# Unit 0's share of the softmax sums moves from GpSimd to TensorE, with x loaded earlier and a new order in four queues

### What is the reference?

```python
h = layernorm(x)
q, k, v = split(h @ W_attn + b_attn)          # 16 heads of 8
q, k = rope(q), rope(k)                       # angles by head index
p = softmax(causal(q @ k.T / sqrt(8)))        # per head, 256 x 256
x = x + (p @ v) @ W_proj + b_proj
h = layernorm(x)
w, i = top_k(h @ Wg + bg, 2); w = softmax(w)
x = x + sum_over_picked(w * (gelu(h @ W1[i] + b1[i]) @ W2[i] + b2[i]))
```

### What does the change do?

Unit 0 is multiplied with ones on TensorE, for all 256 columns, right behind its `value`; the sums over the other units go on in `p_sum`, which now begins at column 32, with unit 1 as the first addend. GpSimd's list of adds is one shorter, and `first_sums` copies from unit 1, so it waits for the exp of unit 1. SyncE issues the load of x at the head of a step, ahead of the copies of the front. In ScalarE's, VectorE's and TensorE's queues some calls change places: `maxima(p + 1, 1, 0, 1)` comes ahead of `second_half`, the gate's matmuls stand further back, `up` 10 and 11 come ahead of `project`, the first two scores and exps of the next pair come earlier. The calls `first_sums(p, 1)` and `outputs(p, 0)` keep their order and place in VectorE's queue.

```diff
@@ -88,12 +88,13 @@
 HIDS = 6
 
 
-KEY_SUMS = [(1, (0, 448), (0, 2), 1), (1, (448, 512), (0, 1), 6), (2, (0, 384), (0, 2), 2),
-            (2, (384, 512), (0, 1), 4), (3, (0, 320), (0, 2), 3), (3, (320, 448), (1, 2), 4),
+
+KEY_SUMS = [(2, (0, 384), (0, 2), 2), (1, (448, 512), (0, 1), 6), (2, (384, 512), (0, 1), 4),
+            (3, (0, 320), (0, 2), 3), (3, (320, 448), (1, 2), 4),
             (3, (448, 512), (1, 2), 6), (4, (0, 192), (0, 2), 5), (4, (192, 256), (0, 2), 7)]
 NKS = len(KEY_SUMS)
 
-KEY_READ = [1, 2, 4, 7, 9]
+KEY_READ = [0, 2, 3, 6, 8]
 
 
 def constants():
@@ -394,21 +395,21 @@
                 sp.dma_start(pair_of(out_pairs, p), acc[:, :, :]).then_inc(stored, 16)
 
             def step(p):
+                if p + 2 < PAIRS:
+                    load_x(p + 2)
                 if p + 1 < PAIRS:
                     front(p + 1)
                 shift(p, 1)
                 if p + 1 < PAIRS:
                     values(p + 1)
-                if p + 2 < PAIRS:
-                    load_x(p + 2)
                 if p + 1 < PAIRS:
                     shift(p + 1, 0)
                 if p:
                     store(p - 1)
 
+            load_x(1)
             front(0)
             values(0)
-            load_x(1)
             shift(0, 0)
             for p in range(PAIRS):
                 step(p)
@@ -463,7 +464,7 @@
                     total = p_sum[:, b, :, KB * j:T].rearrange("p (r g) q -> p r g q", r=NR)[:, :, g0:g1, :]
                     if n == 0:
                         reuse(pool, sums_ps, 2 * p + b - 1)
-                        sofar = probs[:, 0, :, :].rearrange("p r (g q) -> p r g q", g=2)[:, :, :, KB:T]
+                        sofar = probs[:, 1, :, 0:2 * (T - KB)].rearrange("p r (g q) -> p r g q", g=2)[:, :, :, KB:T - KB]
                     else:
                         pool.wait_ge(key_sums, NKP * p + NKS * b + n)
                         sofar = total
@@ -471,10 +472,10 @@
 
             def step(p):
                 loads, more, prev = p + 2 < PAIRS, p + 1 < PAIRS, p > 0
-                add_keys(p, 0, 0, 4)
+                add_keys(p, 0, 0, 3)
                 if more:
                     front_third(p + 1)
-                add_keys(p, 0, 4, NKS)
+                add_keys(p, 0, 3, NKS)
                 if more:
                     add_keys(p, 1, 0, NKS)
                 if loads:
@@ -542,7 +543,7 @@
                 b, u = divmod(n, NSU)
                 reuse(act, pv, NVP * p + NVU * (b - 1) + u + 1)
                 reuse(act, key_sums, NKP * p + NKS * (b - 1) + KEY_READ[u])
-                if u == 0:
+                if u == 1:
                     reuse(act, key_first, 2 * p + b)
                 nc.scalar.activation(probs[:, u, :, 0:WIDTHS[u]], score_ps[:, :, 0:WIDTHS[u]], ACT.Exp, scale=SCALE).then_inc(exps, 1)
 
@@ -576,10 +577,9 @@
                 f, more, prev = p - 1, p + 1 < PAIRS, p > 0
                 if more:
                     front_norm(p + 1)
+                exp(p, 2)
                 if prev:
                     gate_rows(f)
-                exp(p, 2)
-                if prev:
                     gate_exp(f)
                 if more:
                     front_x(p + 1)
@@ -608,12 +608,12 @@
                 if prev:
                     gelu(f, 10)
                     gelu(f, 11)
+                if more:
+                    exp(p + 1, 0)
                 second_norm(p)
                 if more:
-                    exp(p + 1, 0)
+                    exp(p + 1, 1)
                 first_half(p)
-                if more:
-                    exp(p + 1, 1)
 
             front_norm(0)
             act.wait_ge(bias_ps, 1)
@@ -710,10 +710,10 @@
 
             def first_sums(p, b):
 
-                dve.wait_ge(exps, NSP * p + NSU * b + 1)
+                dve.wait_ge(exps, NSP * p + NSU * b + 2)
                 reuse(dve, sums_ps, 2 * p + b - 1)
-                nc.vector.tensor_copy(p_sum[:, b, :, 0:KB].rearrange("p (r g) q -> p r g q", r=NR),
-                                      probs[:, 0, :, :].rearrange("p r (g q) -> p r g q", g=2)[:, :, :, 0:KB]).then_inc(key_first, 1)
+                nc.vector.tensor_copy(p_sum[:, b, :, KB:2 * KB].rearrange("p (r g) q -> p r g q", r=NR),
+                                      probs[:, 1, :, 0:2 * (T - KB)].rearrange("p r (g q) -> p r g q", g=2)[:, :, :, 0:KB]).then_inc(key_first, 1)
 
             def add_keys(p, b):
 
@@ -808,7 +808,6 @@
 
             def step(p):
                 f, loads, more, prev = p - 1, p + 2 < PAIRS, p + 1 < PAIRS, p > 0
-                maxima(p, 1, 0, 1)
                 first_sums(p, 0)
                 if prev:
                     gate_top(f)
@@ -849,6 +848,8 @@
                     weigh(f, 4)
                 if prev:
                     weigh(f, 5)
+                if more:
+                    maxima(p + 1, 1, 0, 1)
                 second_half(p)
 
 
@@ -887,6 +888,7 @@
             maxima(0, 0, 0, NMAX, banks=(max_ps, score_ps))
             max_cut(0, 0)
             front_stats(1)
+            maxima(0, 1, 0, 1)
             for p in range(PAIRS):
                 step(p)
             f = PAIRS - 1
@@ -1006,6 +1008,10 @@
                         last = mm(att[KB * g:KB * g + KB, KB * j:T], v_diag[p % 2][:, j % G, 2 * b + j // G, KB * g:KB * g + KB],
                                   probs[:, u, r, off:off + T - KB * j],
                                   start=(j == 0), stop=True, skip_group_check=True, tile_position=(0, KB * g))
+                if u == 0:
+                    for g in range(G):
+                        last = mm(att[KB * g:KB * g + KB, T:2 * T], ones_of, probs[:, 0, g // NR, T * (g % NR):T * (g % NR) + T],
+                                  start=False, stop=True, skip_group_check=True, tile_position=(0, KB * g))
                 last.then_inc(pv, 1)
 
             def row_sums(p, b):
@@ -1013,7 +1019,7 @@
                 pe.wait_ge(key_sums, NKP * p + NKS * (b + 1))
                 pe.wait_ge(key_first, 2 * p + b + 1)
                 for g in range(G):
-                    last = mm(att[KB * g:KB * g + KB, T:2 * T], ones_of, p_sum[:, b, g, :],
+                    last = mm(att[KB * g:KB * g + KB, T + KB:2 * T], ones_of, p_sum[:, b, g, KB:T],
                               start=False, stop=True, skip_group_check=True, tile_position=(0, KB * g))
                 last.then_inc(sums_ps, 1)
 
@@ -1088,14 +1094,14 @@
             def step(p):
                 f, more, prev = p - 1, p + 1 < PAIRS, p > 0
 
+                value(p, 0)
+                score(p, 2)
                 if prev:
                     gate_rows(f)
-                value(p, 0)
-                if prev:
-                    gate_columns(f)
-                score(p, 2)
                 maxima(p, 1, 1, 2)
                 value(p, 1)
+                if prev:
+                    gate_columns(f)
                 if more:
                     front_x(p + 1)
                 score(p, 3)
@@ -1170,19 +1176,20 @@
                 row_sums(p, 1)
                 if more:
                     max_rows(p + 1, 0)
-                project(p)
-                if prev:
-                    lower(f, 4)
+                if prev:
                     up(f, 10)
                     up(f, 11)
+                project(p)
+                if prev:
+                    lower(f, 4)
                 if more:
                     score(p + 1, 0)
                 if prev:
                     lower(f, 5)
-                transpose_x2(p)
                 if more:
                     score(p + 1, 1)
                     maxima(p + 1, 1, 0, 1)
+                transpose_x2(p)
 
 
             pe.wait_ge(loaded_c, 16 * NC_DMA)
```

More of the change, by code:

```diff
@@ L1089, in step @@
                 f, more, prev = p - 1, p + 1 < PAIRS, p > 0
+                value(p, 0)
+                score(p, 2)
                 if prev:
                     gate_rows(f)
-                value(p, 0)
+                maxima(p, 1, 1, 2)
+                value(p, 1)
                 if prev:
                     gate_columns(f)
-                score(p, 2)
-                maxima(p, 1, 1, 2)
-                value(p, 1)
                 if more:
@@ L1172, in step @@
                     max_rows(p + 1, 0)
+                if prev:
+                    up(f, 10)
+                    up(f, 11)
                 project(p)
@@ L1175, in step @@
                     lower(f, 4)
-                    up(f, 10)
-                    up(f, 11)
                 if more:
```

### What does the profiler show before the change?

How to read it: one execution, slowest core, us unless ns; L and a number is a source line. 1 busy time by engine, 2 the same in 40 slices (tenths; PEclk the granted TensorE clock), 3 DMA queues, 4 the chain that set the end, 5 groups by cost and what they waited for, 6 DMA issues and landing times.

```text
span 555.8 us, 16475 instructions
## 1 busy us (share of the span) xinstructions
PE 416.2 (75%) x7007; PEld 290.1 (52%) x7007; DVE 315.6 (57%) x832; ACT 261.9 (47%) x361; POOL 201.8 (36%) x237
## 2 busy tenths in 40 slices
PE   2436744986879876887878867886878888688787
PEld 1113422564656655564746646564646665465676
DVE  4547334945568456844667445945667475555524
ACT  2223312645275735655185624745285636356351
POOL 5517341525244172616243252525253244310100
PEclk9758565898799989998899978999999999699979
DMA  6533310232014301322014300332014300000000
GB/s 203 140 80 89 84 44 12 58 85 74 3 29 116 75 26 32 83 71 63 4 31 115 98 4 4 87 84 72 3 32 114 80 4 21 1 3 4 19 2 19
DMA packets 32849, 30.10 MB, mean 54 GB/s; under 512 B 4341, under 2 KB 28424, under 8 KB 32648
## 3 DMA queue, kind: packets, MB, share of 16 engines
q1 hardware_dynamic: 32776, 29.05, 19.6%
HBM read 4.52 MB, written 2.10 MB: 12 GB/s over the span
## 4 chain that ended last, share of the span: by engine, by line
PE 36%; DVE 23%; SPq 17%; ACT 12%; issue 7%; DMA 5%; POOL 1%; ACTq 0%; DVEq 0%; POOLq 0%
SPq L382 13%; PE down L1084 10%; DVE neg_max L692 9%; PE up L1072 7%; DMA xs<-L_attn_x 4%; ACT xn L505 4%; ACT probs L547 3%; PE max L948 3%; DVE rsum L736 3%; PE att L1006 2%; PE max L956 2%; PE att L1023 2%; ACT L547 2%; SPq L389 2%; SPq L359 1%
## 5 line engine op out<-in xcount | busy, mean ns | idle before, releaser
L470 POOL TENSOR_TENSOR p_sum<-p_sum,probs 128x256 f32<-128x256 f32 (+2 forms) x120 | 107.7, 897 | 92.1 <-ACT probs L547 78.5
L692 DVE TENSOR_REDUCE neg_max<-max 128x4 f32<-128x1024 f32 (+3 forms) x93 | 97.2, 1045 | 54.9 <-PE max L956 54.8
L547 ACT ACTIVATE probs<-score 128x1024 f32<-128x1024 f32 (+1 forms) x80 | 75.1, 939 | 83.7 <-PE score L989 82.6
L553 ACT ACTIVATE hidden<-up,b_col 128x512 f32<-128x512 f32 x87 | 59.0, 687 | 87.8 <-PE up L1072 87.5
L1084 PE MATMUL down<-w_sb,hidden 128*128 128x128 f32 x720 | 97.4, 292 | 3.2 <-ACT hidden L553 3.2
L1084 PEld LDWEIGHTS down<-w_sb,hidden 128*128 128x128 f32 x720 | 90.2, 203 | 9.8 <-ACT hidden L553 8.2
L805 DVE SCALAR_TENSOR_TENSOR acc<-down,combine,acc 128x128 f32<-128x128 f32 x180 | 50.6, 344 | 74.9 <-PE down L1084 74.9
L1006 PE MATMUL att<-probs,v_diag 128*32 128x256 f32 (+7 forms) x1024 | 59.6, 322 | 10.7 <-ACT probs L547 9.6
L470 POOL TENSOR_TENSOR p_sum<-probs 128x896 f32<-128x896 f32 x15 | 31.3, 2090 | 94.6 <-ACT probs L547 94.6
L948 PE MATMUL max<-mask_q,ident_b 64*64 64x128 bf16 (+1 forms) x372 | 27.1, 282 | 44.3 <-DVE neg_max L692 36.7
L1006 PEld LDWEIGHTS att<-probs,v_diag 128*32 128x32 f32 x1024 | 33.2, 117 | 37.3 <-ACT probs L547 15.4
(11 more groups left out here) (146 smaller groups left out, 631.3 us busy)
## 6 DMA issues: line engine op xcount, KB each, us to landing
v_diag<-v_tok SPq DMA_DIRECT2D x128, 64.0 KB, 2.0
q_stack<-q_parts SPq DMA_DIRECT2D x48, 128.0 KB, 2.4
k_stack<-k_parts SPq DMA_DIRECT2D x48, 128.0 KB, 2.4
xs<-L_attn_x SPq DMA_DIRECT2D x8, 256.0 KB, 3.1
layer_out<-acc SPq DMA_DIRECT2D x8, 256.0 KB, 2.3
q_stack<-q_stack SPq DMA_DIRECT2D x8, 128.0 KB, 2.4
w_f<-L_ffn_W SPq DMA_DIRECT2D x1, 768.0 KB
w_sb<-L_ffn_W SPq DMA_DIRECT2D x1, 768.0 KB
```

The lines of the kernel that those rows point to most:

```text
L470: pool.tensor_tensor(total, sofar, new, ALU.add).then_inc(key_sums, 1)
L547: nc.scalar.activation(probs[:, u, :, 0:WIDTHS[u]], score_ps[:, :, 0:WIDTHS[u]], ACT.Exp, scale=SCALE).then_inc(exps, 1)
L553: nc.scalar.activation(hidden[:, n % HIDS, :], banks[n % len(banks)][:, :], ACT.Gelu, bias=b1_col[:, n:n + 1]).then_inc(gelus, 1)
L692: nc.vector.tensor_reduce(neg_max[:, b * NQ + qt, :].rearrange("p (r m) -> p r m", r=NR)[:, :, m:m + n], banks[u % len(banks)][:, :, 0:n * ...
```

### How fast was the old version?

| | before |
|---|---|
| median of three runs | 552.29 us (550.06 to 553.62) |
| the profiled execution: its own time, its span | 557.54 us, 555.8 us |
| TensorE matmul busy | 416.2 us (75%) |
| VectorE busy | 315.6 us (57%) |
| ScalarE busy | 261.9 us (47%) |
| GpSimd busy | 201.8 us (36%) |
| granted TensorE clock, mean | 0.886 of full |
| chain that ended last, shares of the span | TensorE 36%, VectorE 23%, SyncE's queue 17%, ScalarE 12%, DMA 5%, GpSimd 1% |

### What was predicted before the run?

No engine was taken as full: each step is a ring through TensorE, VectorE, ScalarE and SyncE's queue. 552 + 22 (later wait) - 9 (step 0 and its load) + 5 (ones matmuls) - 10 (new order) = 560 us, range 538 to 576.

### What happened to the run time?

The edit cost 3.8% of the run time.

The changed kernel takes 572.82 us (median of four runs, 572.46 to 574.94) against 552.95 us for the kernel before in the same comparison. The ratio is 1.0385, with a 95% interval of 1.0333 to 1.0438: slower by 20 us.

What follows compares the result with a forecast made beforehand.

Steps and rivals of the forecast that it cites:

- the wait after the gain of the load: VectorE's wait for exp 6 net of the early x load: +22 us in steps 1 to 7, -9 us around step 0.
- the new sums: Ones matmuls add 0.64 us sixteen times, 10 us of TensorE, of which 5 us were put on the path.
- GpSimd's saved add: GpSimd loses its largest add, 31.3 us in all, but idled 94.6 us for exps before it; brings nothing.
- Some 25 us come back from the x load: VectorE's wait ahead of the statistics, 32.0 us over eight loads, goes; the first load can't gain.
- The order gains about 10 us: New order at the step's end fills TensorE's wait for yT, brings exp 2 forward: -10 us in all.
- `value(5)` starts 5.2 us later for want of exp 6: On TensorE, behind first_sums(p, 1) and outputs(p, 0): start moves from 251.36 to about 256.6, holding lower(2), score 7, weigh(2).
- The step that failed: VectorE reaches the next maxima about 2.5 us later in steps 1 to 5, even without its 2.9 us x wait.
- the first step keeps its gain: Step 0 has no gelus, so it and the load ahead of it keep their gain: -9 us.
- The ones matmuls: On TensorE, 0.64 us sixteen times, 10 us of its time, 5 us of them on the path.
- The named way to the other side: Stall fills only TensorE's wait for maxima; 35 us gain against 20 us cost, 537 us; faster by over 1%: 0.25.

### Why the kernel became slower, and where the prediction was right or wrong

The main cause is one wait in the wrong place in a queue. `first_sums(p, 1)`, a copy of 0.23 us for the second sequence of a pair, was made to read unit 1 and so to wait for exp 6 instead of exp 5, and ScalarE runs exp 6 only behind four gelus and the table loads around them. In VectorE's queue this copy stands ahead of `outputs(p, 0)`, which divides the first sequence's output and doesn't need it. TensorE's `value(5)`, its first multiplication for the second sequence, can't start before `outputs(p, 0)` is done. TensorE stood idle for 5.2 us in each of six steps, 5.6 us in the last and 3.0 us in the first, 39.7 us in all. With the two calls swapped and nothing else, the kernel took 526.4 instead of 572.8 us; with only the later wait put into the kernel before, that took 582.5 instead of 553.9 us. Of the 46.4 us that the swap gives back, 14.0 go through TensorE's clock: behind the wait it was granted 0.50 to 0.64 of full speed over 4.6 us, and with the wait filled by useless matmuls, so that the clock stayed at 1.00, the kernel took 558.8 us. The other 32.4 are the wait itself.

The low clock is a loss against the kernel with the swap and not against the kernel before, which has low stretches of its own: the mean granted clock of the profiled execution is 0.886 before, 0.898 with the change, 0.931 with the swap and 0.933 with the wait filled. With the early load alone it is 0.915.

The Trainium skill, in "PSUM — Partial Sum Buffer", section "Engine vs sequencer instructions", says that the queues of ScalarE, VectorE and GpSimd are strictly first in, first out. The trace agrees: in step 3 of the changed kernel the reciprocal of `outputs(p, 0)`, whose input was there at 250.1, started at 256.08, right behind the copy.

Set one behind the other, the parts measured: early x load -26.8 us (553.9 to 527.1), new order -11.4 (to 515.8), new sums with the calls swapped +10.7 (to 526.4), the wait ahead of `outputs` +46.4 (to 572.8). The price of the wait depends on this order. Put alone into the kernel before, it cost 28.6 us, as VectorE's wait for x shrank from 32.0 to 13.9 us: where x was late, VectorE had to wait anyway. The early load removed what had hidden part of the new wait.

The prediction was slower, 560 us in a range of 538 to 576. The direction was right and 572.8 lies in the range, but the slowdown was forecast as 8 us and measured as 20. Two terms of the sum were too small: the wait after the gain of the load (13 forecast, 19.6 measured) and the new sums (5 forecast, 10.7 measured with the calls swapped). Point by point:

- GpSimd's saved add brings nothing: the profiles agree. GpSimd's busy time fell by 31 us, and its largest add now waits 173.1 us for exps instead of 94.6. No run tried this add by itself.
- Some 25 us come back from the x load: right, 26.8 us with the load alone.
- The order gains about 10 us: right in size, 11.4 us on top of the load. Which of the moved calls gains it was not tried.
- `value(5)` starts 5.2 us later for want of exp 6: right. The trace shows 5.19 us of idle time, and `value(5)` starts 8.90 us after the row sums where it started 3.62 after them.
- The step that failed is the next one: that in the steps with an x load VectorE reaches the maxima behind the statistics only about 2.5 us later than before. From the row sums of sequence 0 to those maxima it took, in step 3, 11.56 us before (247.74 to 259.30, the line below) and 15.77 after (249.54 to 265.31), 4.2 us more; over the five such steps it took 11.6 and 16.4 us on average, 4.8 us more.

```profile
259.30 1.19 DVE L692 TENSOR_REDUCE neg_max<-max 128x4 f32<-128x1024 f32 x1
```

I had priced the wait as a wait alone. TensorE came out of it with a granted clock of 0.64 over 4.6 us in step 3, and of 0.50 to 0.59 in the others: `value` took 1.08 us instead of 0.64 and `lower(2)` 2.73 to 3.79 instead of 2.05, and VectorE's `weigh(2)`, statistics and maxima stand behind that. With TensorE given useless matmuls through the wait, the same stretch took 14.2 us in each of the five steps, 2.6 us more than before (0.4 of it for the ones matmuls), and the kernel 558.8 us, 14.0 us less. So the forecast of 2.5 us holds at the full clock, and what it lacked is the clock. My sum held 13 us for the wait after the gain of the load (+22 and -9); measured it is 19.6 (46.4 less 26.8).
- That the first step keeps its gain, having no gelus, so that it and the load ahead of it give 9 us, was wrong too: `value` waited 2.96 us there, and the first logits of the gate came at 98.61 us, where they came at 101.32 before and at 94.59 with the calls swapped.
- The ones matmuls, which sum unit 0 on TensorE, put 5 us on the path: wrong with the calls swapped, where the kernel took 526.2 us with them cut from 256 to 32 columns and 526.4 with all. The new sums do cost 10.7 us there, but not through the width of these matmuls. Likely it is the same copy, which still waits 3.5 us with the next maxima behind it; that was not tried alone. In the changed kernel itself the ones matmuls stand behind the wait, right ahead of `lower(2)`; some 3 us there by my estimate (0.4 us in seven steps), not tried either.

The named way to the other side, that the stall only fills time in which TensorE waits anyway for the maxima, did not come true: the swap alone gives 46 us back, more than the 39.7 us of the stall.

For the clock, the Trainium skill says in "TensorE: Matmul & The Clock Gate", section "Loop structure matters more than you think", that a loop with a long DMA wait ahead of its matmuls lets TensorE go cold. The stretches agree, here for a wait on VectorE: behind 5.2 idle us the clock was 0.50 to 0.64, and with the same wait filled it stayed at 1.00.

### What carries over to other kernels?

When an instruction is given another source, find what its new wait is behind in the producer's queue, and what stands behind it in its own: a copy of 0.23 us cost 46 us here, through a neighbour that didn't need it. Price a new idle stretch of TensorE as the wait and what the clock takes from the matmuls behind it (here 32 and 14 us). When two waits end in the same place, removing one lays the other bare: the same wait cost 28.6 us with x late and 46.4 with x early. And don't price work on TensorE by its busy time before you know what stands behind it: with the calls swapped, ones matmuls of an eighth of the columns changed the time by 0.2 us.

### What did the runs show of the hardware?

Useless matmuls made a program faster: 140 of 128 x 512, 4.86 us in each of seven steps, took 14.0 us off the time, because the granted clock behind them stayed at 1.00 instead of 0.50 to 0.64. That is 2.0 us a step, and the rows of `value`, ones and `lower(2)` show where: in the seven steps `lower(2)` started 0.86 us sooner after `value` and took 2.05 us instead of 3.4 on average. Behind one and the same wait of 5.2 us the clock was not the same in each step: 0.50 over the next 4.6 us in four of the seven, 0.54, 0.59 (behind 5.6 us) and 0.64 in the others.
